# Row softmax of a graph attention layer: weight and maximum as scale and bias of ScalarE's exponential

## What was changed

The row maximum is kept for all columns (`row_max`), and VectorE subtracts it no more. Instead of multiplying the rows by the weight, VectorE writes `minus_max` = −alpha × row_max, and ScalarE computes exp(alpha × row − alpha × max) with one activation for each column and head, 56 for a chunk, in three parts hooked to three successive turns. The hooks behind it move up by two turns.

```diff
-        quad_max, alpha = cv(P, SLOTS, 4, HEADS), cv(P, GATHER_CHUNK + ENDS, HEADS)
+        alpha, minus_max = cv(P, GATHER_CHUNK + ENDS, HEADS), cv(P, GATHER_CHUNK + ENDS, HEADS)
...
-        HOOKS = dict({f"move_{k}": k - STEPS for k in range(STEPS)}, soft_max=12, exp_scores=13, weights=13, exp_rows=14, normalise=15, turn=16, take_turned=17, product=18,
-                     take_product=19, sums=20, add=21, square=22, variance=23, root=24, scale=25)
+        HOOKS = dict({f"move_{k}": k - STEPS for k in range(STEPS)}, soft_max=12, exp_scores=13, weights=13, exp_rows_0=14, exp_rows_1=15, exp_rows_2=16, normalise=17, turn=18, take_turned=19,
+                     product=20, take_product=21, sums=22, add=23, square=24, variance=25, root=26, scale=27)
+        EXP_PARTS = [(0, 8), (8, 18), (18, GATHER_CHUNK)]
...
-            def exp_rows(rows, n):
+            def exp_rows(rows, by, columns, n):
                 act.wait_ge(w_ready, n)
-                nc.scalar.activation(rows, rows, ACT.Exp).then_inc(w_exp, 1)
+                for t in range(*columns):
+                    for h in range(HEADS):
+                        row = rows[:, t, FEAT * h:FEAT * (h + 1)]
+                        last = nc.scalar.activation(row, row, ACT.Exp, bias=minus_max[:, by + t, h:h + 1],
+                                                    scale=alpha[:, by + t, h:h + 1])
+                if columns[1] == rows.shape[1]:
+                    last.then_inc(w_exp, 1)
...
-                total(quad_max[:, slot], en_rf, ALU.max)
-                done(total(quad(pair_a, q), bent[:, slot]), a_leaky, q + 1)
-                tt(en_rf, en_rf, bcast(quad_max[:, slot], FEAT), ALU.subtract).then_inc(a_used, 1)
+                total(quad(row_max, q), en_rf, ALU.max)
+                total(quad(pair_a, q), bent[:, slot]).then_inc(a_used, 1)
...
-            def weigh(rows, by):
-                tt(heads(rows), heads(rows), bcast(by, FEAT), ALU.mult).then_inc(w_ready, 1)
+            def weigh(columns, to=slice(0, GATHER_CHUNK)):
+                stt(minus_max[:, to, :], alpha[:, to, :], -1.0, row_max[:, columns, :], ALU.mult, ALU.mult).then_inc(w_ready, 1)
```

More of the change, by code:

```diff
@@ L303, in gnn_kernel @@
         prod_used, node_seq, a_weighed = sem("prod_used"), sem("node_seq"), sem("a_weighed")
-        a_leaky = sem("a_leaky")
         final_ready, scattered = sem("final_ready"), sem("scattered")
@@ L404, in gnn_kernel @@
         sums_rows = run_rows.rearrange("p f t -> p t f")[:, 1:GATHER_CHUNK + 1, :]
+        row_max = cv(P, T, HEADS)
         cv = carver(r3[:])
-        quad_max, alpha = cv(P, SLOTS, 4, HEADS), cv(P, GATHER_CHUNK + ENDS, HEADS)
+        alpha, minus_max = cv(P, GATHER_CHUNK + ENDS, HEADS), cv(P, GATHER_CHUNK + ENDS, HEADS)
         cv = carver(dinv[:])
@@ L1188, in exp_last_scores, with exp_chunk @@
                 nc.scalar.activation(pair_c[:, at, :], pair_c[:, at, :], ACT.Exp).then_inc(exp_done, 1)
-            def exp_rows(rows, n):
+            def exp_rows(rows, by, columns, n):
                 act.wait_ge(w_ready, n)
-                nc.scalar.activation(rows, rows, ACT.Exp).then_inc(w_exp, 1)
+                for t in range(*columns):
[5 more added lines that the diff above has]
+                    last.then_inc(w_exp, 1)
+            def exp_chunk(c, n):
+                exp_rows(chunk(work, c), 0, (0, GATHER_CHUNK), n)
             def take_turned(width, n):
@@ L1231, in _ @@
                 exp_all()
-                exp_rows(chunk(work, EARLY), 1)
+                exp_chunk(EARLY, 1)
                 take_turned(MSG, EARLY + 1)
@@ L1240, in _ @@
                 for c in early:
-                    exp_rows(chunk(work, c), c + 2)
+                    exp_chunk(c, c + 2)
                     take_turned(MSG, EARLY + c + 3)
@@ L1246, in _ @@
                 after, late = in_time([
-                    ("exp_scores", exp_scores, early), ("exp_rows", lambda c: exp_rows(chunk(work, c), c + 1), early),
+                    ("exp_scores", exp_scores, early), *((f"exp_rows_{k}", lambda c, at=at: exp_rows(chunk(work, c), 0, at, c + 1), early) for k, at in enumerate(EXP_PARTS)),
                     ("take_turned", lambda c: take_turned(MSG, c + 1), early),
@@ L1254, in _ @@
                 exp_last_scores()
-                exp_rows(chunk(work, EARLY), EARLY + 1)
-                exp_rows(first_rows, EARLY + 2)
+                exp_chunk(EARLY, EARLY + 1)
+                exp_rows(first_rows, GATHER_CHUNK, (0, ENDS), EARLY + 2)
                 take_turned(MSG, EARLY + 1)
@@ L2499, in weights @@
                 step(tt(alpha[:, 0:GATHER_CHUNK, :], pair_c[:, at, :], of_all, ALU.mult))
-                weigh(work[:, at, :], alpha[:, 0:GATHER_CHUNK, :])
+                weigh(at)
             def ends_spread(of, first_last):
@@ L2529, in last_weights @@
                 step(v.reciprocal(of_all, of_all))
-                tt(alpha[:, 0:GATHER_CHUNK, :], pair_c[:, at, :], of_all[:, 2 * ENDS:, :], ALU.mult)
+                step(tt(alpha[:, 0:GATHER_CHUNK, :], pair_c[:, at, :], of_all[:, 2 * ENDS:, :], ALU.mult))
                 step(tt(alpha[:, GATHER_CHUNK:, :], pair_c[:, 0:ENDS, :], of_all[:, 0:ENDS, :], ALU.mult))
-                weigh(work[:, at, :], alpha[:, 0:GATHER_CHUNK, :])
-                weigh(first_rows, alpha[:, GATHER_CHUNK:, :])
+                weigh(at)
+                weigh(first, slice(GATHER_CHUNK, GATHER_CHUNK + ENDS))
             first, early, by_chunk = slice(0, ENDS), range(EARLY), []
@@ L2568, in _ @@
                     at = columns_of(c)
-                    weigh(work[:, at, :], pair_c[:, at, :])
+                    step(v.tensor_copy(alpha[:, 0:GATHER_CHUNK, :], pair_c[:, at, :]))
+                    weigh(at)
                     normalise(work[:, at, :], at, alpha[:, 0:GATHER_CHUNK, :], n + 1)
```

## What the kernel has to compute

```python
feat_src = (feat @ W2s + b2s).reshape(n, H, F)
feat_dst = (feat @ W2d + b2d).reshape(n, H, F)
en = feat_src[src]
ev = feat_dst[dst]
e = jax.nn.leaky_relu(en + ev, negative_slope=NEG_SLOPE)
e = jnp.sum(e * attn, axis=-1, keepdims=True)
m = jax.ops.segment_max(e, dst, num_segments=n)
m = jnp.where(jnp.isfinite(m), m, 0.0)
ee = jnp.exp(e - m[dst])
denom = jax.ops.segment_sum(ee, dst, num_segments=n)
alpha = ee / jnp.maximum(denom[dst], 1e-09)
msg = jax.nn.softmax(en * r_feat * alpha, axis=-1)
g_agg = jax.ops.segment_sum(msg, dst, num_segments=n)
g_sum = jnp.sum(g_agg, axis=1)
rst = (feat + g_sum) @ W1 + b1
```

## Where the time went without the edit

| | |
|---|---|
| median of 3 | 1805.34 us (1805.03 to 1808.98) |
| profiled execution, time / span | 1798.87 us / 1797.1 us |
| VectorE (DVE) busy | 1315.1 us, 73% |
| GpSimd (POOL) busy | 1293.3 us, 72% |
| ScalarE (ACT) busy | 483.4 us, 27% |
| busy in the stretch 1460 to 1500 us | DVE 38.83, ACT 13.87, POOL 12.45 us |
| busy in the stretch 1540 to 1580 us | DVE 38.73, ACT 18.40, POOL 33.43 us |

### One profiled run, no edit

How to read it: one execution, slowest core, us unless ns; L and a number is a source line. 1 busy time by engine, 2 the same in 40 slices (tenths; PEclk the granted TensorE clock), 3 DMA queues, 4 the chain that set the end, 5 groups by cost and what they waited for, 6 DMA issues and landing times.

```text
span 1797.1 us, 14406 instructions
## 1 busy us (share of the span) xinstructions
PE 728.0 (41%) x3676; PEld 543.9 (30%) x3676; DVE 1315.1 (73%) x2383; ACT 483.4 (27%) x1063; POOL 1293.3 (72%) x1871
## 2 busy tenths in 40 slices
PE   7920445455514006515434003266314776651500
PEld 3310212122202005415433003165313766651400
DVE  9952789899989978785657886388763989986300
ACT  7922311111101023514324212133201234432100
POOL 8877588788888858858888288860088847888776
PEclk9965778788757558859767555578656577765655
DMA  8156511111100123304223510000001111110000
GB/s 325 46 171 237 202 29 25 29 30 32 29 18 14 54 80 97 118 27 129 90 74 121 189 59 4 6 25 21 31 12 23 29 30 34 33 30 9 10 11 10
DMA packets 62302, 114.24 MB, mean 64 GB/s; under 512 B 25827, under 2 KB 46856, under 8 KB 61432
## 3 DMA queue, kind: packets, MB, share of 16 engines
q1 hardware_dynamic: 24432, 80.96, 12.4%
q0 software_dynamic: 31808, 12.77, 5.0%
q10 hardware_dynamic: 5960, 19.43, 3.0%
HBM read 61.13 MB, written 55.21 MB: 65 GB/s over the span
## 4 chain that ended last, share of the span: by engine, by line
POOL 54%; issue 17%; DVE 16%; PE 8%; ACT 2%; DMA 2%; another core or an unknown queue 0%; ACTq 0%; POOLq 0%; SPq 0%; DVEq 0%; PEld 0%; PEldq 0%
POOL out L917 12%; POOL joined L774 10%; POOL gtmp L764 7%; POOL A_dst L774 7%; POOL edge_sums L865 5%; POOL work L774 5%; PE bank L1296 4%; POOL A_msg L774 4%; POOL A_msg L859 3%; DVE work L1519 2%; DVE A_dst L1519 2%; DVE stat L1530 1%; DVE work L2306 1%; DVE joined L1519 1%; POOL out_short L774 1%
## 5 line engine op out<-in xcount | busy, mean ns | idle before, releaser
L764 POOL MEMSET gtmp<- 64x64 f32 x846 | 142.2, 168 | 199.7 <-DMA table<-A_dst 131.3
L1345 PE MATMUL bank<-w2fold,work 128*128 128x384 f32 x392 | 182.0, 607 | 200.0 <-DVE work L1519 183.1
L917 POOL DMA_INDIRECT out<-A_dst,out_i x196 | 217.4, 1109 | 59.5 <-POOL gtmp L764 33.8
L774 POOL DMA_INDIRECT A_dst<-in_x,dst_i x196 | 214.9, 1097 | 58.2 <-issue 29.9
L1530 DVE TENSOR_REDUCE work<-work 128x80 f32<-128x1280 f32 (+3 forms) x147 | 204.6, 1421 | 64.7 <-issue 36.7
L774 POOL DMA_INDIRECT joined<-x_pos,A_tmp x168 | 175.2, 1043 | 49.1 <-POOL gtmp L764 30.7
L1345 PEld LDWEIGHTS bank<-w2fold,work 128*128 128x128 f32 x392 | 85.8, 236 | 295.5 <-issue 250.3
L1519 DVE TENSOR_TENSOR work<-bank,work 128x384 f32<-128x384 f32 (+1 forms) x294 | 153.6, 589 | 0.2
L1012 ACT ACTIVATE work<-A_tmp,b1col,w1col 65x256 f32<-65x256 f32 x98 | 58.8, 600 | 341.5 <-PE bank L1345 275.2
L1383 PE MATMUL bank<-nodes_w,small 128*128 128x128 f32 (+1 forms) x784 | 118.6, 309 | 71.6 <-ACT small L1041 65.0
L774 POOL DMA_INDIRECT work<-table,pos_i x96 | 128.1, 1335 | 26.8 <-POOL gtmp L764 21.9
(11 more groups left out here) (394 smaller groups left out, 2162.9 us busy)
## 6 DMA issues: line engine op xcount, KB each, us to landing
work<-in_x SPq DMA_DIRECT2D x26, 960.0 KB
x_pos<-joined SPq DMA_DIRECT2D x13, 990.0 KB
out<-work ACTq DMA_DIRECT2D x13, 960.0 KB
A_tmp<-ew_turned_rows ACTq DMA_DIRECT2D x49, 130.0 KB
table<-A_dst SPq DMA_DIRECT2D x2, 3136.0 KB
edge_sums<-A_dst SPq DMA_DIRECT2D x2, 3136.0 KB
table<-A_dst SPq DMA_DIRECT2D x13, 448.0 KB
A_tmp<-in_edge_attr_2x SPq DMA_DIRECT2D x49, 112.0 KB
```

What stands on the lines that cost most here:

```text
L764: pool.memset(tile, 0.0).then_inc(cleared, 1)
L774: pool.indirect_dma_start(out=column(t), out_offset=None, in_=of, in_offset=bass.IndirectOffsetOnAxis(ap=idx[:, t:t + 1], axis=0), bounds_ ...
L917: pool.indirect_dma_start(out=out, out_offset=bass.IndirectOffsetOnAxis(ap=out_i[:, t:t + 1], axis=0), in_=A_dst[:, t, :], in_offset=None, ...
L1345: last = nc.tensor.matmul(banks[2 * (u % PAIRS_DEEP) + j][:, 0:PATHS], hid_rows[:, u % PAIRS_DEEP, j * P:(j + 1) * P], w2_rows[:], start=T ...
```

## On the chip

New time over old: 1.0102, so slower.

The kernel after takes 1826.98 us (median of 16, 1811.23 to 1831.94) against 1807.36 us before (median of 16, 1799.36 to 1811.7): 19.6 us more, ratio 1.0102, 95% interval 1.0086 to 1.0118. The executions of one kernel spread over more than 10 us, so the ratio counts and not one execution. The ratio is estimated from all executions and can differ from the quotient of the two medians by about 0.1%.

What follows compares the result with a forecast made beforehand. GpSimd's chain of result stores was taken to set the end: first store +20 us at 0.3 us per exponential, +30 at 0.4, then a few us more, sum +27 us, giving 1832 us, range 1811 to 1862.

Steps and rivals of the forecast that it cites:

- What counts is the start of the stores: GpSimd's 196 result stores set the end; what counts is chunk 0's readiness, then whether chunks keep pace with the stores.
- Price of one small exponential: On ScalarE, each 32-element exponential lasts about 0.41 us, 0.3 to 0.4 us each with overlap, 17 to 22 us per chunk.
- Each part holds ScalarE for longer than VectorE's turn: On ScalarE, each part of 16 to 20 exponentials takes 5 to 7 us, outlasts VectorE's 1.6 us turn and stalls it.
- Saved VectorE work: Subtractions and seven of fourteen multiplies leave VectorE, about 35 us in all, about 12 us of it before the first store.
- The later turns: Chunk 0's final scale moves from turn 25 to 27, behind two more scores, masked moves and chunk 2's weights.
- The path of chunk 0: Chunk 0's weights ready about 5 us sooner, row normalisation at 1447 instead of 1435 us, most regained by chunk 1's weights.
- The sum, +27 us: Whole kernel: later first store plus a few us afterwards, +27 us in all, 1832 us predicted.
- The few us behind the first store: After the first store, chunks with moves take 46 us or more against some 43 for their stores: a few us more.
- The strongest way to the other side: Exponentials overlap to 0.1 us each, ScalarE keeps ahead, saved VectorE work outweighs later turns: about 1799 us; faster given 0.09.

## Afterwards

### Why the prediction was right, and which of its sizes were off

The main cause: the change moves work from VectorE to ScalarE, where it is dearer, and puts it in front of the small copies that feed VectorE's scores. 32 us of VectorE work go, 110 us of ScalarE work come. VectorE then stands idle for 29.3 us instead of 9.3 before the first store of the result, which therefore comes 19.2 us later (112.4 against 93.2 us, counted from one masked move of VectorE inside the layer, which starts at 1402.94 us after and at 1393.85 before). All points in time below are counted from that move. The stores that follow are one chain on GpSimd to the end. With the same schedule and the same VectorE work, but each part of a chunk as one plain exponential, the kernel took 1800.75 us against 1804.97 before, ratio 0.9973, where the change has 1.0102: a difference of 1.3%, 23 us, for the small exponentials alone. That run leaves the weight and the maximum out of the exponential.

- **What counts is the start of the stores.** Right. GpSimd, which issues the stores one after another, waits for VectorE only before the first store and once, 5.5 us, before chunk 1. In the profiles of the two kernels and of six variants the stretch up to the first store and the stores behind it add up to the measured differences within about 5 us.
- **Price of one small exponential, 0.41 us long and one every 0.3 to 0.4 us.** Right, at the low end: 0.411 us, one every 0.311 us. Two of its inputs come from memory, the scale and the bias. With a constant scale and no bias from memory one is 220 ns, every 0.126 us, and the kernel takes 1806.55 us, level with 1806.93 before; with the scale alone from memory 320 ns, every 0.219 us. So each operand read from memory adds about 0.1 us to the length and 0.09 us to the distance (the bias as the step from one to two; it was not run alone). The Trainium skill, page "ScalarE: Activation LUTs", section "What ACT_TABLE_LOAD costs", gives 186 ns and 0.833 ns per element with constants, about 93 ns for each pointer operand, and an overlap of about 93 ns between neighbours. By those figures 32 elements take an estimated 213, 306 and 399 ns, with one starting every 120, 213 and 306 ns; the runs agree within 14 ns (220, 320, 411, and 126, 219, 311).
- **Each part holds ScalarE for longer than VectorE's turn, and stalls it.** Right: parts of 16 and 20 exponentials take 5.0 and 6.2 us (5 to 7 forecast), a quad of scores takes VectorE 1.5 us (1.6 forecast), and VectorE waits 4.39, 5.50 and 5.50 us at chunk 0's three parts. Its wait ends when the small copy behind the part is done.
- **Saved VectorE work.** Right: about 35 us were forecast for the layer, 32 us measured, about 12 us of it ahead of the first store, measured 11.4 (72.5 against 83.9 us busy, with one plain exponential per chunk and no later turns). That variant took 9.1 us less than before (1795.85 against 1804.97 us, ratio 0.9945).
- **The later turns.** Right that they cost something: final scale at turn 27 instead of 25, alone, gave 1814.14 against 1804.97 us. They put 13.1 us more VectorE work before the first store. With the changed VectorE work and plain exponentials they take back about half of what is saved (1800.75 against 1795.85 us; the intervals overlap a little). But put back, with the 56 exponentials in one turn, the kernel took 1830.69 us (ratio 1.0150): the exponentials then hold VectorE for 16.6 us at once.
- **The path of chunk 0.** Right: its weights came 4.3 us sooner (5 forecast), its normalisation ended 12.6 us later (12 forecast), and chunk 1's weights were ready 1.1 us later (2.5 forecast), since the saved work made up for the waits at chunk 0's parts. The other 18 us of the delay come between those weights and the first store: 8.5 us more VectorE work, since the final scale moved back two turns, and 9.6 us more idle time, most of it at chunk 1's own parts. The forecast named both.
- **The sum, +27 us, was too large.** The first store was given +20 us for one exponential every 0.3 us and +30 for 0.4, and the forecast went to the middle. At the measured 0.311 us it was +19.2 us, so the term, taken at 25 us, was mis-sized. The measured change is +19.6 us, and the time of 1826.98 us lies within the range of 1811 to 1862.
- **The few us behind the first store came for another reason.** They were put down to chunks with masked moves, 46 us or more against 43 us of stores. No such chunk made GpSimd wait. It waited 5.5 us for chunk 1, since chunk 0 gives it only 20 columns to store (33 us) and chunk 1's final scale follows 39 us behind chunk 0's. The stores themselves lasted 2.3 us less in sum (215.1 against 217.4 us), so that 3.3 us were left (305.3 against 302.0). That the few us came out about right was luck.
- **The strongest way to the other side had its price right and its outcome wrong.** With one exponential every 0.1 us, ScalarE was to keep ahead and the saved work to outweigh the later turns, for about 1799 us. The run with one every 0.126 us was level with before. Its VectorE work before the first store was no less (83.3 against 83.9 us busy: saved work and later turns cancel), and its idle time was 19.4 us and not 9.3. By its profile the first store even came 9.5 us later, of which stores shorter by 4.8 us take back a half; the other 5 us by which the profile and the level medians differ are not explained.

Not settled: whether the exponentials spread over more turns would hide more. That was not tried. The bias alone from memory was not run either.

### What to carry to other kernels

Before folding a multiply and a subtraction of VectorE into ScalarE's scale and bias, count how many elements one instruction then covers: here a scale for each row of 32 turned one instruction of 1.70 us into 56 that take 17.4. Before moving work to an engine that is only a quarter busy, look at what that engine hands to the busy one in between: here, with two buffers ahead, stretches of 5.0 and 6.2 us in its in-order queue cost the busy one 4.4 and 5.5 us of waiting. And where a chain of stores runs to the end, price a change by what stands ahead of its first store, including the turns that a new stage adds; of the 32 us of VectorE work saved here, some 11 stood there.

### What was not expected of the hardware

The kernel's time was not linear in ScalarE's load. With the same schedule, three plain exponentials of 2.1 us in all per chunk gave a ratio of 0.9973, and 56 small ones with 7.1, 12.3 and 17.4 us gave 0.9999, 1.0019 and 1.0102. Neighbours among the first three cannot be told apart; the step to the last is clear. Why it is so much larger stays open.

TensorE's clock can lengthen a wait that looks like ScalarE's. With constant operands, TensorE's granted clock fell from 1.00 to 0.50 at the end of chunk 0's parts, eight matmuls went from 0.98 to 1.76 us, and VectorE's longest wait (5.85 us) ended on a ScalarE copy that had itself waited 2.48 us for TensorE.
